# Position products, first softmax, norms and query scales placed differently in an eight-core transformer layer

## The diff under test

- The centring products of the first position norm (`rel_center(0)`) stand behind the up projections instead of ahead of them. The product that spreads the null rows (`rows_mm`), its copy and the square of the null key leave the mixture and stand in the first softmax.
- The first softmax takes its maximum in one reduction instead of two, and writes its exponentials to PSUM banks 2 and 3 instead of back to SBUF; the sums and the normalisation read them there.
- The products with `xT_b` go to banks 6 and 7, behind the position spread. The eight centred output weights are all made behind the second scores; in the place of the first four stand four `warm` matmuls. Of the `warm` matmuls around the second softmax, 8 are taken out.
- The variance's inverse root and the query gains are powers on GpSimd (`query_gain`, 128x8 each) instead of a logarithm and an exponential on ScalarE, so that both extra table loads go. The query squares are floored by `k_floor` and no longer multiplied by the inverse variance.
- GpSimd makes 5 low parts instead of 6, VectorE 3 instead of 2; the order of `split_hi`, `wout_copy` and `split_lo` changes.

The diff, without the renamed constants and semaphores:

```diff
...
 AG = 4
-HIGH_DVE, LOW_POOL = 4, 6
+HIGH_DVE, LOW_POOL = 4, 5
 AJ = AH // AG
...
         sq_x = sb("sq_x", [P, D])
-        ln = {n: sb(f"ln_{n}", [P, 1]) for n in ("ss", "log", "inv_var", "rstd", "half_log")}
+        ln = {n: sb(f"ln_{n}", [P, 1]) for n in ("ss", "var", "rstd")}
         ssk, k_floor, mk, rk = (sb(n, [P, 1]) for n in ("ssk", "k_floor", "mk", "rk"))
...
         sq_q = sb("sq_q", [P, HP, P])
-        mq, lq, rq = (sb(n, [P, CH]) for n in ("mq", "lq", "rq"))
+        mq, rq = (sb(n, [P, CH]) for n in ("mq", "rq"))
         c_max, c_sum, c_inv = (sb(n, [P, CH]) for n in ("c_max", "c_sum", "c_inv"))
...
             return ps[:, 4:8, 0:AJ * SEQ].rearrange("p g (j k) -> p g j k", j=AJ)
+
+        def exp_b(half):
+            return ps[:, 2 + half, 0:AH * SEQ // 2].rearrange("p (h k) -> p h k", h=AH)
+
+        def by_half(t):
+            return t.rearrange("p h (a k) -> p h a k", a=2)
...
             mm.then_inc(s["spread_mm"], 1)
-            rel_center(0)
             pe.wait_ge(d["ups"], 16)
...
                 mm.then_inc(s["up_mm"], 1)
-            pe.wait_ge(s["gate_s"], 3)
-            pe.wait_ge(d["pair"], 16)
-            pe.matmul(ps[:, 3, 0:ROW_W], pair_at("last_row"), pair_at("rows"), start=True, stop=True).then_inc(s["rows_mm"], 1)
+            rel_center(0)
             pe.wait_ge(d["downs"], 16)
...
             pe.matmul(ps[:, 0, 0:P], wqkv[:, D:2 * D], yT[:], start=True, stop=True).then_inc(s["qk_mm"], 1)
-            pe.wait_ge(s["rows"], 1)
+            pe.wait_ge(s["gate_s"], 3)
             pe.matmul(ps[:, 3, 0:P], wqkv[:, 0:D], yT[:], start=True, stop=True).then_inc(s["qk_mm"], 1)
...
             rel_center(1)
+            pe.wait_ge(d["att"], 16)
+            pe.matmul(ps[:, 0, 0:D], att_at("wprojT"), center[:], start=True, stop=True).then_inc(s["wc_mm"], 1)
+            pe.wait_ge(d["pair"], 16)
+            pe.matmul(ps[:, 0, P:P + ROW_W], pair_at("last_row"), pair_at("rows"), start=True, stop=True).then_inc(s["rows_mm"], 1)
+            rel_spread(1)
+            pe.wait_ge(s["b_sub"], 2)
             pe.wait_ge(s["xT_b"], 1)
-            pe.matmul(ps[:, 0, 0:P], center[:], xT_b[:], start=True, stop=False)
-            pe.matmul(ps[:, 3, 0:D], xT_b[:], center[:], start=True, stop=False)
-            pe.wait_ge(d["att"], 16)
-            pe.wait_ge(s["v_sb"], 1)
-            pe.matmul(ps[:, 2, 0:D], att_at("wprojT"), center[:], start=True, stop=True).then_inc(s["wc_mm"], 1)
-            rel_spread(1)
-            pe.wait_ge(d["woutT"], 16)
-            pe.wait_ge(s["b_sub"], 2)
-            wout_center(0, 4)
+            pe.matmul(ps[:, 6, 0:P], center[:], xT_b[:], start=True, stop=False)
+            pe.matmul(ps[:, 7, 0:D], xT_b[:], center[:], start=True, stop=False)
+            warm(WARM["softmax"], 4)
             pe.wait_ge(s["rel_pre"], 2)
...
             pe.wait_ge(s["oT_b"], 1)
-            pe.matmul(ps[:, 0, 0:P], wproj_c[:], oT_b[:], start=False, stop=True).then_inc(s["xcT_mm"], 1)
-            pe.matmul(ps[:, 3, 0:D], oT_b[:], wproj_c[:], start=False, stop=True).then_inc(s["xc_mm"], 1)
+            pe.matmul(ps[:, 6, 0:P], wproj_c[:], oT_b[:], start=False, stop=True).then_inc(s["xcT_mm"], 1)
+            pe.matmul(ps[:, 7, 0:D], oT_b[:], wproj_c[:], start=False, stop=True).then_inc(s["xc_mm"], 1)
             bias_mm(6, SEQ // NB).then_inc(s["bias_mm"], 1)
...
             pe.wait_ge(d["wq"], 16)
-            pe.wait_ge(s["wout_c"], 1)
             for hp in range(HP):
...
             pe.wait_ge(s["kd"], 1)
+            pe.wait_ge(s["xc_read"], 1)
             pe.transpose(ps[:, 7, 0:P], kd[:].rearrange("p a d -> p (a d)"), ident[:]).then_inc(s["kdT_mm"], 1)
             query_squares(0)
-            pe.wait_ge(s["xc_read"], 1)
-            warm(2, 3)
+            warm(1, 3)
             pe.wait_ge(s["kTb"], 2)
...
             scores(1)
+            pe.wait_ge(d["woutT"], 16)
+            wout_center(0, HP)
...
-            wout_center(4, HP)
-            pe.wait_ge(s["c_scaled"], 2)
-            warm(1, 6)
-            pe.wait_ge(s["c_biased"], 2)
-            warm(2, 6)
-            pe.wait_ge(s["c_sum"], 1)
-            warm(2, 6)
             pe.wait_ge(s["c_max"], 2)
-            warm(2, 6)
+            warm(1, 5)
             pe.wait_ge(s["c_sub"], 2)
-            warm(2, 6)
+            warm(1, 5)
             pe.wait_ge(s["wout_c"], 2)
...
             rel_squares(0)
-            act.wait_ge(s["rows_mm"], 1)
-            copy(rows_sb[:], ps[:, 3, 0:ROW_W]).then_inc(s["rows"], 1)
-            act.wait_ge(s["rows"], 1)
-            act.activation(scrap[:], row("null_k_row"), ACT.Square, accum_out=null_stat[:, 0:1]).then_inc(s["null_ss"], 1)
...
+            act.wait_ge(s["rows_mm"], 1)
+            copy(rows_sb[:], ps[:, 0, P:P + ROW_W]).then_inc(s["rows"], 1)
             for i, v in enumerate(KEY_HALVES):
                 act.wait_ge(s["b_sub"], i + 1)
-                act.activation(b_prob[:, :, v], b_prob[:, :, v], ACT.Exp).then_inc(s["b_exp"], 1)
+                act.activation(exp_b(i), b_prob[:, :, v], ACT.Exp).then_inc(s["b_exp"], 1)
             rel_tanh(1)
-            act.preload_act_table_set(LOG_SET)
+            act.wait_ge(s["rows"], 1)
+            act.activation(scrap[:], row("null_k_row"), ACT.Square, accum_out=null_stat[:, 0:1]).then_inc(s["null_ss"], 1)
             act.wait_ge(s["wc_mm"], 1)
-            copy(wproj_c[:], ps[:, 2, 0:D]).then_inc(s["wproj_c"], 1)
+            copy(wproj_c[:], ps[:, 0, 0:D]).then_inc(s["wproj_c"], 1)
             act.wait_ge(s["pTb_mm"], 1)
...
-            wout_copy(0)
-
             act.wait_ge(s["xcT_mm"], 1)
-            copy(xgT[:], ps[:, 0, 0:P], scale=main_at("g_norm")).then_inc(s["xgT"], 1)
+            copy(xgT[:], ps[:, 6, 0:P], scale=main_at("g_norm")).then_inc(s["xgT"], 1)
             act.wait_ge(s["xc_mm"], 1)
-            act.activation(sq_x[:], ps[:, 3, 0:D], ACT.Square, accum_out=ln["ss"][:]).then_inc(s["xc_read"], 1)
+            act.activation(sq_x[:], ps[:, 7, 0:D], ACT.Square, accum_out=ln["ss"][:]).then_inc(s["xc_read"], 1)
             act.wait_ge(s["kv_mm"], 1)
             act.activation(sq_k[:], ps[:, 4, 0:CD], ACT.Square, accum_out=ssk[:]).then_inc(s["ssk"], 1)
-            act.wait_ge(s["xc_read"], 1)
-            link(act.activation(ln["log"][:], ln["ss"][:], ACT.Ln, scale=1.0 / D, bias=main_at("ln_eps")))
-            act.activation(ln["rstd"][:], ln["log"][:], ACT.Exp, scale=-0.5).then_inc(s["rstd"], 1)
-            act.activation(ln["inv_var"][:], ln["log"][:], ACT.Exp, scale=-1.0).then_inc(s["inv_var"], 1)
-            act.activation(ln["half_log"][:], ln["log"][:], ACT.Identity, scale=-0.5,
-                           bias=main_at("log_shift")).then_inc(s["half_log"], 1)
...
-            def query_gain(i):
-
-                v = HEAD_HALVES[i]
-                act.wait_ge(s["mq"], i + 1)
-                link(act.activation(lq[:, v], mq[:, v], ACT.Ln, scale=LN_SCALE))
-                act.activation(rq[:, v], lq[:, v], ACT.Exp, scale=-0.5, bias=ln["half_log"][:]).then_inc(s["rq"], 1)
-
             def exponential(i):
...
-            act.wait_ge(s["half_log"], 1)
-            query_gain(0)
             act.wait_ge(s["qc_mm"], 2)
...
             split_hi(4)
-            query_gain(1)
             exponential(0)
+            split_hi(5)
+            wout_copy(0)
             wout_copy(1)
-            split_hi(5)
+            exponential(1)
             split_hi(6)
-            exponential(1)
-            split_hi(7)
             for n in range(3):
...
                 act.activation(*values_c(n), ACT.Identity, bias=main_at("null_v")).then_inc(s["oT"], 1)
-            act.preload_act_table_set(EXP_SET)
-
+                if n == 1:
+                    split_hi(7)
...
             pool.tensor_scalar(xT_b[:], xT, main_at("b_proj"), None, ALU.add).then_inc(s["xT_b"], 1)
-            pool.wait_ge(s["null_ss"], 1)
-            link(pool.tensor_scalar(null_stat[:, 1:2], null_stat[:, 0:1], NORM_FLOOR, None, ALU.max))
-            link(pool.tensor_tensor(null_stat[:, 2:3], null_stat[:, 1:2], power[:], ALU.pow))
             pool.wait_ge(s["v_sb"], 1)
...
+            pool.wait_ge(s["null_ss"], 1)
+            link(pool.tensor_scalar(null_stat[:, 1:2], null_stat[:, 0:1], NORM_FLOOR, None, ALU.max))
+            link(pool.tensor_tensor(null_stat[:, 2:3], null_stat[:, 1:2], power[:], ALU.pow))
             pool.tensor_scalar(k_gain[:], main_at("k_scale"), main_at("q_scale"), 8.0, ALU.mult, ALU.mult).then_inc(s["k_gain"], 1)
...
                                ALU.add).then_inc(s["k_floor"], 1)
+            link(pool.tensor_scalar(ln["var"][:], ln["ss"][:], 1.0 / D, LN_EPS, ALU.mult, ALU.add))
+
+            def query_gain(i):
+
+                v = HEAD_HALVES[i]
+                pool.wait_ge(s["mq"], i + 1)
+                pool.tensor_tensor(rq[:, v], mq[:, v], power[:].broadcast_to([P, CH // 2]), ALU.pow).then_inc(s["rq"], 1)
+
             pool.wait_ge(s["k_square"], 1)
```

(38 more changed lines are left out.)

## The computation

```
x = x + attn(mixture(x))          # mixture: top 2 of 8 experts and a shared one, leaky gates
    # attn: 16 heads of 8, softmax over the HEADS (axis=1), projection and bias
x = x + ffn(cond2(x))
    # cond2: xn = ln(x, g_norm); q = l2norm(xn @ Wq) * q_scale; k = l2norm([null_k, xn @ Wk]) * k_scale
    #        sim = 8 * q k^T + rel_pos_bias + causal and key mask; softmax over the keys
    #        out = ln((attn @ [null_v, v]) @ Wout, g_out)
    # rel_pos_bias: pos @ w0 + b0 -> ln -> silu -> @ w1 + b1 -> ln -> silu -> @ w2 + b2
    # ffn, 2 loops: z = z + sum over top 2 of 8 experts of w_e * (silu(n @ w1) * (n @ w3)) @ w2, n = rmsnorm(z)
```

## The kernel as it stood

| what | before |
|---|---|
| time, median of 3 runs | 64.49 us (64.27 to 64.7) |
| the profiled execution's own time | 64.35 us |
| its span on the slowest core (core 4) | 62.6 us (cores: 61.1 to 62.6) |
| busy: TensorE (PE) | 56.0 us, 89% |
| busy: VectorE (DVE), ScalarE (ACT), GpSimd (POOL) | 37.9, 34.0 and 21.8 us |
| granted TensorE clock, mean of the eight cores | 0.998 to 1.0 |
| chain of waits that ended last | PE 75%, DMA 8%, ACT 6%, issue 3% |

### Profiler output for the unedited kernel

One profiled execution on the slowest core, in us unless ns is written; L12 is line 12 of the kernel. 1 busy time (PEld: TensorE's weight loads), 2 busy tenths in 40 slices (PEclk: granted clock), 3 DMA queues, 4 the chain that ended last, 5 costly groups with the idle time before them and its releaser, 6 DMA issues.

```text
span 62.6 us, 1664 instructions; the slowest of 8 cores (61.1 to 62.6 us)
## 1 busy us (share of the span) xinstructions
PE 56.0 (89%) x634; PEld 44.0 (70%) x637; DVE 37.9 (60%) x125; ACT 34.0 (54%) x92; POOL 21.8 (35%) x51
## 2 busy tenths in 40 slices
PE   4998899999698699899989979999997999999940
PEld 1353878777676588678427778888995988899930
DVE  0107456158882466599856937999930479998220
ACT  4302342464595079792894965779532388793200
POOL 5620008517387518980898018400000320000000
PEclk9999999999999999999999999999999999999999
DMA  0897999999999820000000000000000000000001
GB/s 0 174 120 227 280 309 353 334 302 296 332 293 340 330 84 0 0 21 0 0 0 0 10 0 0 0 0 0 0 0 0 0 0 5 10 0 0 0 0 42
DMA packets 2172, 6.05 MB, mean 97 GB/s; under 512 B 370, under 2 KB 1140, under 8 KB 1780
## 3 DMA queue, kind: packets, MB, share of 16 engines
q1 hardware_dynamic: 2164, 5.94, 32.0%
HBM read 5.88 MB, written 0.07 MB: 95 GB/s over the span
## 4 chain that ended last, share of the span: by engine, by line
PE 75%; DMA 8%; ACT 6%; issue 3%; POOL 1%; DVE 1%; SPq 1%
PE ps L557 11%; DMA gates_sb<-in_gates 8%; PE ps L522 7%; PE ps L525 6%; PE ps L528 6%; PE ps L541 4%; PE ps L472 4%; PE ps L372 3%; PE ps L434 3%; ACT w_hi L624 3%; PE ps L340 2%; PE ps L453 2%; PE ps L317 2%; PE ps L400 1%; PE ps L332 1%
## 5 line engine op out<-in xcount | busy, mean ns | idle before, releaser
L289 PE MATMUL ps<-const-bfloat16-1.0 128*128 128x512 bf16 x24 | 8.0, 459 | 1.1 <-PEq L1212 0.8
L749 ACT ACTIVATE tanh_f<-ps,st_half_t 128x256 f32<-128x256 f32 x16 | 7.1, 471 | 1.7 <-PE ps L528 1.3
L522 PE MATMUL ps<-w_hi,nT_hi 128*128 128x512 f32 x16 | 6.7, 418 | 0.9 <-ACT nT_hi L624 0.9
L805 POOL TENSOR_TENSOR w_lo<-w_sb,w_hi 128x512 fp32r<-128x512 f32 x6 | 7.5, 1280 | 0.0
L1134 DVE SCALAR_TENSOR_TENSOR h_f<-ps,rt_w,a_f 128x256 f32<-128x256 f32 x16 | 7.0, 477 | 0.0
L525 PE MATMUL ps<-w_lo,nT_hi 128*128 128x512 f32 x16 | 6.5, 406 | 0.0
L528 PE MATMUL ps<-w_hi,nT_lo 128*128 128x512 f32 x16 | 6.0, 394 | 0.0
L1129 DVE SCALAR_TENSOR_TENSOR a_f<-tanh_f,ps 128x256 f32<-128x256 f32 x16 | 5.9, 413 | 0.0
L624 ACT ACTIVATE hT_f<-ps 128x512 f32<-128x512 f32 (+1 forms) x8 | 4.4, 544 | 2.6 <-PE ps L541 1.6
L289 PEld LDWEIGHTS ps<-const-bfloat16-1.0 128*128 128x128 bf16 x27 | 2.9, 116 | 3.9 <-issue 2.2
L867 POOL TENSOR_TENSOR st_half_t<-st_ms,power 128x1 f32<-128x1 f32 x2 | 1.1, 553 | 12.7 <-DVE st_ms L1117 9.6
(11 more groups left out here) (223 smaller groups left out, 120.0 us busy)
## 6 DMA issues: line engine op xcount, KB each, us to landing
w_sb<-in_w SPq DMA_DIRECT2D x3, 1024.0 KB, 13.7
woutT_sb<-in_w_outT SPq DMA_DIRECT2D x1, 512.0 KB, 7.6
wq_sb<-in_w_q SPq DMA_DIRECT2D x1, 512.0 KB, 8.4
gates_sb<-in_gates SPq DMA_DIRECT2D x1, 320.0 KB, 5.2
ups_sb<-in_ups SPq DMA_DIRECT2D x1, 320.0 KB, 5.7
downs_sb<-in_downs SPq DMA_DIRECT2D x1, 320.0 KB, 6.3
wqkv_sb<-in_w_qkv SPq DMA_DIRECT2D x1, 192.0 KB, 6.6
att_sb<-in_att SPq DMA_DIRECT2D x1, 192.0 KB, 6.4
```

Of the source, the lines that this page charges most:

```text
L289: pe.matmul(ps[:, bank, :], ones[:, 0:P], ones, start=True, stop=True)
L522: pe.matmul(ps[:, GU_BANKS[e], :], nT_hi[:], w13_hi[:, e, :], start=True, stop=False)
L749: act.activation(tanh_f[:, e, :], ps[:, GU_BANKS[e], 0:F], ACT.Tanh, scale=st[l]["half_t"][:]).then_inc(s["tanh_f"], 1)
L805: pool.tensor_tensor(w13_lo[:, e, :], w13_sb[:, e, :], w13_hi[:, e, :].bitcast(F32), ALU.subtract).then_inc(s["w13_lo"], 1)
```

## Forecast, written ahead of the run

TensorE was taken to carry most of the chain, with short hand-overs between four engines up to the feed-forward. Gains 0.3 + 0.2 + 0.8, less about 0.4 for the query gains: 0.9 off 64.49, so 63.6 us, range 62.7 to 65.2.

## Timing with the edit

The kernel now needs 6.3% more time.

The kernel after takes 69.23 us (median of 4 runs, 68.55 to 69.55) beside 64.59 us for the kernel before; the ratio is 1.063, with a 95% interval of 1.055 to 1.070. It is 6% slower.

The account below looks back on a forecast made before the run.

Parts of the forecast that it names:

- the cost of the query gains on GpSimd: Second attention: eight-column powers replace 0.5 us on ScalarE, assumed 0.6 to 1.0 us; second gain at 28.0 to 28.8.
- The reading of the chain: Up to the feed-forward, short hand-overs between four engines; the second gain, 28.23 us before, costs 0 to 0.6 us.
- the strongest way to the other side: Eight-column powers cost about 2.5 us each, delaying the scores' second half: about 66.5 us; slower by over 1% had 0.19.
- a fall of the clock: Clock falls from 1.0 where warm matmuls are gone, into the expert loops: about 66.5 us; slower by over 1%, 0.19.
- 0.3 us of gain up to the end of the first attention: Rows product taken out brings the first attention about 0.45 us forward; some is given back, 0.3 us kept.
- Taking the waits out at the end of the second softmax: Values product behind warm matmuls and second exponential behind two splits no longer wait; worth 0.8 us.
- the 0.4 for the gains: Second attention: about 0.4 us taken off the sum for query gains as GpSimd powers, from a cost of 0 to 0.6.
- The last table load: Table load at 34.65 us, end of the second attention: hidden, costs nothing.

## Looking back

### Why the prediction was wrong

The forecast was 63.6 us, 0.9 us below before, with a range of 62.7 to 65.2; 69.23 us was measured, 6% slower (ratio 1.063, 1.055 to 1.070).

**The main cause: the two eight-column powers on GpSimd take 1.65 us each, and they stand on the second attention's chain.** The scores of each half are scaled only when its power is done, and everything up to the feed-forward follows from there. A one-column power takes 0.55 us, so seven more columns cost 1.10 us, 0.157 us each, twice. The second scaling of the scores started at 31.30 us instead of 28.38; 0.8 us of this lies ahead of the first attention's output, the rest is the powers'. Two runs bracket it. With the powers cut to one column and nothing else changed, the kernel took 64.17 us instead of 69.23. With only the query gains of the kernel before turned into these powers, it took 67.02 us, 4% slower than before.

**The step that failed.** It is the cost of the query gains on GpSimd. The forecast put the power at "0.6 to 1.0 us" for eight columns, with no row behind the upper figure, allowed "0 to 0.6 us" of delay and took off about 0.4 in its sum. Beside ScalarE's logarithm and exponential the powers cost 2.1 us (17.0 instead of 14.9 us between the first attention's output and the feed-forward, in the kernel before with the gains alone). The reading of the chain was right: the second scaling waited for the second gain. It was the size that was off. The forecast named cost per column as the strongest way to the other side, at 2.5 us each and 66.5 us in all, and gave too little weight to it. That the kernel took 66.6 us once the second fall of the clock was prevented (next paragraphs) does not bear out that 66.5: the powers took 1.65 us each and not 2.5, and another fall was still in it. The trace of the kernel before had only one-column powers, and they could not tell a fixed cost from a cost per column. A row did show that a power is not ordinary arithmetic: 0.58 us at 128x1, where a product and sum with constants took 0.19 at the same size.

The Trainium skill, "GPSIMD Engine Reference", section "Elementwise — side-by-side cycle accounting", gives about 2.6 cycles per element for a two-input operation of a core that handles 16 lanes at once. For plain two-input arithmetic the trace agrees that a column costs little: 128x32 took 0.25 us and 128x512 took 1.27, so (1.27 - 0.25) / 480, about 2 ns a column. The power does not follow that figure, at 157 ns a column; for it the measurement decides.

**The term left out of the sum: TensorE's clock.** The late scaling left TensorE idle for 2.66 us before the values products, in a place from which the change had also taken warm matmuls. The granted clock fell from 1.0 to 0.5 on all eight cores of the profiled run, and the last twelve output products took 2.93 us instead of 1.89. With nine warm matmuls put in there (the change had taken out seven at this place) the clock held and the kernel took 66.6 us, 2.6 us less by the medians and 2.2 by the spans, although the second scaling still started at 31.22 us. With short powers and no matmul put in it held too. So neither the powers nor the missing matmuls make this fall alone. The forecast's sum had nothing for it. It had named a fall of the clock as a danger, as an alternative to the powers; it came in addition, as their consequence.

The Trainium skill, "TensorE: Matmul & The Clock Gate", section "The HAM clock gate", says that the gate follows how busy TensorE has been recently and knows two levels, 1.2 and 2.4 GHz. By that rule an idle wait can also slow the work behind it, and the trace agrees: 0.5 after the idle 2.66 us, 1.0 where the same wait was filled.

**An earlier fall, in the first softmax.** The forecast kept 0.3 us of gain up to the end of the first attention; on the slowest core the first attention's output was read 0.8 us later instead (21.9 us against 21.1). On five of eight cores of the profiled run the clock also fell for some 3 us from 16 or 17 us on, and the warm matmuls there ran at the lower clock (three in 1.49 us). These five cores read the output at 21.5 to 21.9 us, the three without the fall at 19.6 to 19.8, the cores of the kernel before at 19.6 to 21.1; so the fall turned a gain into a loss. Two warm matmuls ahead of the rows product removed this fall on all eight cores of each of three profiled runs, of three kernels (in two further runs a single core still had a mean clock of 0.974); with the powers short they took 0.9 us off (63.27 instead of 64.17). Alone, with the powers long, they helped in one run of four (67.41 us) and not in the median (69.37): in the slowest core of the profiled run the later fall then lasted into the expert loop. Which of the products moved in or out of this stretch brought the fall about was not tried.

**What was right.** Taking the waits out at the end of the second softmax was priced at 0.8 us. From the second scaling of the scores to the first write of the feed-forward the kernel before took 7.6 us (28.38 to 35.99), the kernel with one-column powers 6.9 (28.97 to 35.89) and the one with nine more warm matmuls 6.9 (31.22 to 38.13): 0.7 less. With the powers at one column, two warm matmuls more and no fall, the kernel took 63.27 us. Its counterpart in the forecast is the sum without the 0.4 for the gains, 64.49 less 1.3, or 63.2. The two warm matmuls were no part of the change, so the agreement covers the rest of the sum and not each of its terms. The last table load (1.28 us) was priced at nothing: it had ended at 35.93 us, under output products that ran until 35.97.

By the spans of the slowest cores, 66.8 less 62.6 makes 4.2 us: 2.2 from the powers' extra columns, 2.1 from the second fall, 0.8 up to the first attention's output, where the first fall lies, less 0.8 for the rest of the change from there to the feed-forward, and less 0.1 behind that. This is the profiled run, of 68.55 us. In the other three behind the median of 69.23 us one core had a mean clock of 0.899, where the profiled slowest core had 0.923, and a span of 67.5 to 67.8 us; no trace shows what it lost there.

### What to carry to other kernels

A power on GpSimd is cheap for one column and not for eight (0.55 and 1.65 us here): before an operation is moved to an engine in another shape than the trace has, treat its cost per column as open and weigh the chances by it. A wait that a change lengthens on a chain through TensorE should be priced with TensorE's idle time in it: here 2.66 us idle halved the clock and cost 2.1 us more, as much as the delay itself. The warm matmuls could be left out here only where the wait that they had filled stayed short: without them the clock held behind one-column powers and fell behind those of eight.

### What the runs showed of the hardware that was not expected

- GpSimd's power: 0.55 to 0.58 us for 128x1 in all eight profiled runs, 1.64 to 1.65 us for 128x8 in the five that have it.
- The clock's falls and its recovery differ from core to core though the programs are the same. In the kernel after, core 4 fell near 34.1 us and was back at 1.0 near 40.9, and three of its eight cores had no fall in the first softmax. With two warm matmuls in the first softmax, core 0 stayed at 0.5 from 34.1 to about 44.4 us, with TensorE busy for most of it, while the other seven cores of that run were back at 1.0 by 41.
- The fall in the first softmax had no long idle stretch ahead of it. On core 4 the clock fell at 17.1 us; TensorE had been busy for 0.59 us of the one from 15 to 16 us and for 0.79 of the next, with 0.62 us idle at the most at a time. On core 4 of the kernel before the same two stretches had 0.60 and 0.81 us busy, and the clock stayed at 1.0. Why one fell and the other did not stays open.
- TensorE stood still in the first attention's value products, with no wait that the profile shows, on single cores: 0.74 us on core 4 of the kernel before, 0.77 and 1.07 us on two cores of it with the gains alone, 1.21 us on one core with one-column powers and two warm matmuls. Each time the slowest core was among them. No core of the kernel after had this gap. It was not followed up; 0.74 us of it is in the span of the kernel before, so what the first fall cost is more than the 0.8 us of the sum above.
